# Three parts of q and k stored per channel, and a new order of the work, in a fused attention and feed-forward kernel

**Profiler page.** How to read it: one execution, slowest core, us unless ns; L and a number is a source line. 1 busy time by engine, 2 the same in 40 slices (tenths; PEclk the granted TensorE clock), 3 DMA queues, 4 the chain that set the end, 5 groups by cost and what they waited for, 6 DMA issues and landing times.

```text
span 1625.5 us, 53262 instructions
## 1 busy us (share of the span) xinstructions
PE 1489.9 (92%) x15622; PEld 983.0 (60%) x15622; DVE 1289.0 (79%) x4841; ACT 1106.2 (68%) x2666; POOL 654.4 (40%) x521
## 2 busy tenths in 40 slices
PE   4779999999999999999999999999999999999985
PEld 2346566666666666666666666566666666666654
DVE  5878888888888888888888888888888888888741
ACT  2357777777777777777777777767767776777652
POOL 3224433444443344454334444433444443444322
PEclk9989999999999999999999999999999999999997
DMA  4112222221222222122222212222221222221100
GB/s 129 57 37 67 75 75 72 65 72 39 72 76 72 73 65 73 42 69 76 72 73 65 73 45 66 75 73 72 65 73 46 65 75 73 73 64 61 56 19 17
DMA packets 120028, 105.79 MB, mean 65 GB/s; under 512 B 30004, under 2 KB 111076, under 8 KB 119992
## 3 DMA queue, kind: packets, MB, share of 16 engines
q1 hardware_dynamic: 119992, 105.33, 21.2%
HBM read 23.14 MB, written 10.91 MB: 21 GB/s over the span
## 4 chain that ended last, share of the span: by engine, by line
PE 49%; DVE 16%; SPq 15%; issue 10%; DMA 3%; POOL 3%; ACT 3%; DVEq 1%; POOLq 0%; ACTq 0%
PE bank L1088 26%; SPq L437 13%; PE slot L1037 8%; PE bank L1061 8%; DVE slot L834 8%; DMA q_aug<-max_rows 3%; POOL act_T_low L528 3%; PE bank L1080 3%; DVE row_max L834 2%; PE bank L1098 2%; DVE act_T_high L971 1%; ACT qk L607 1%; SPq L444 1%; DVE relu_T L935 1%; PE bank L1072 1%
## 5 line engine op out<-in xcount | busy, mean ns | idle before, releaser
L834 DVE CUSTOM_DVE_ANT_0 slot<-slot,dist 128x333 f32<-128x333 f32 (+1 forms) x1536 | 734.0, 531 | 70.2 <-PE slot L1037 54.6
L647 ACT ACTIVATE probsT<-slot 128x333 f32<-128x333 f32 (+1 forms) x1536 | 573.6, 439 | 79.2 <-PE slot L1042 75.2
L1037 PE MATMUL slot<-q_aug,k_aug 62*128 62x333 f16 (+1 forms) x1536 | 245.1, 314 | 32.4 <-DMA q_aug<-max_rows 21.6
L528 POOL TENSOR_TENSOR act_T_low<-relu_T,act_T_high 128x666 fp32r<-128x666 f32 x128 | 204.0, 1605 | 144.6 <-DVE act_T_high L971 84.3
L1037 PE MATMUL slot<-k_aug,q_aug 48*128 48x333 f16 (+1 forms) x1536 | 242.5, 312 | 6.0 <-DVE row_max L834 2.3
L1061 PE MATMUL bank<-probsT,v_sb 128*32 128x333 f32 (+1 forms) x3072 | 243.9, 450 | 2.6 <-DVE x2T_low L827 1.4
L834 DVE DVE_READ_ACCUMULATOR2_ANT row_max<- 128x1 f32 (+1 forms) x1536 | 215.4, 140 | 0.0
L565 POOL TENSOR_TENSOR x<-x,h_mid 128x768 f32<-128x768 f32 x32 | 58.4, 1825 | 385.2 <-DVE x L906 385.2
L1088 PE MATMUL bank<-w2T,act_T_high 128*128 128x256 f32 (+1 forms) x768 | 196.7, 294 | 15.8 <-POOL act_T_low L528 14.8
L1042 PEld LDWEIGHTS slot<-blocks 64*128 64x128 f16 (+1 forms) x3072 | 168.9, 102 | 36.3
L1088 PE MATMUL bank<-w2T,act_T_low 128*128 128x256 f32 (+1 forms) x768 | 188.0, 283 | 0.0
(11 more groups left out here) (133 smaller groups left out, 2818.0 us busy)
## 6 DMA issues: line engine op xcount, KB each, us to landing
v_sb<-v_next SPq DMA_DIRECT2D x32, 768.0 KB, 3.7
q_aug<-qk_parts SPq DMA_DIRECT2D x768, 20.8 KB, 1.9
k_aug<-qk_parts SPq DMA_DIRECT2D x768, 20.8 KB, 1.9
h_old<-h_bias SPq DMA_DIRECT2D x32, 384.0 KB, 2.6
imgA<-x_dram SPq DMA_DIRECT2D x32, 256.0 KB, 2.8
out_dram<-x SPq DMA_DIRECT2D x32, 256.0 KB
imgB<-x_dram SPq DMA_DIRECT2D x32, 128.0 KB, 2.5
q_aug<-max_rows SPq DMA_DIRECT2D x256, 2.6 KB
```

What stands on the lines that cost most here:

```text
L528: pool.tensor_tensor(act_T[1][:, m:m + 2, :], relu_T[:, m:m + 2, :], act_T[0][:, m:m + 2, :].bitcast(F32), ALU.subtract).then_inc(squares_ ...
L647: last = act.activation(probsT[0:rows(t), h % RING, t, :], slot[k][0:rows(t), i, 0:S], ACT.Exp, scale=slope(h) / UNIT)
L834: last = dve.tensor_tensor_reduce(slot[k][0:rows(t), i, 0:S], slot[k][0:rows(t), i, 0:S], dist[0:rows(t), (2 - t) * P:(2 - t) * P + S], 1. ...
L1037: last = pe.matmul(slot[k][0:rows(t), a, 0:S], lhs, rhs, start=True, stop=(what == "max"))
```

**Old kernel.**

| | before |
|---|---|
| median of 3 runs | 1624.01 us (1622.95 to 1630.74) |
| the profiled execution, its time | 1627.31 us |
| the profiled execution, its span | 1625.5 us |
| TensorE busy | 1489.9 us, 92% |
| VectorE busy | 1289.0 us, 79% |
| ScalarE busy | 1106.2 us, 68% |
| GpSimd busy | 654.4 us, 40% |
| DMA issues from `qk_parts` | 2 x 768, 20.8 KB each, 1.9 us to landing |
| chain that ended last | PE 49%, DVE 16%, SyncE's queue 15%, issue 10% |

**Computes.**

```python
h = jnp.concatenate([clip(sum(abs(conv(x))), 0, 1), txt], axis=1)   # 333 x 256
qkv = layernorm(h) @ W_qkv.T + b_qkv
scores = einsum('bhqd,bhkd->bhqk', q, k) / sqrt(16) - slope[h] * abs(i - j)
h = h + (softmax(scores) @ v) @ W_out.T + b_out
h = h + bitlinear(relu(bitlinear(layernorm(h), w_fc) + low_rank) ** 2, w_proj)
```

**Change tried.**

`qk_parts` now holds six planes for each channel instead of two parts: high, low, high of q and high, high, low of k. VectorE makes the high planes 0 and 3 as before and copies them to 2 and 4 (a new semaphore, `high_copied`); GpSimd writes 1 and 5. A group's heads now lie in 32 neighbouring partitions over both chunks, so one transfer fills all 48 rows of one operand half: four for a group where there were twelve. All of q and k must therefore be there before the first fill. SyncE's order of fills and maxima, GpSimd's order, the table `ORDER` and the banks are new too. Each half of the parts now waits until the fills of group 3 have landed.

```diff
--- before.py
+++ after.py
@@ -42,9 +42,7 @@
 
 
 HALF = P // 2
-Q_PARTS = [0, 0, 1]
-K_PARTS = [0, 1, 0]
-KPROD = HD * len(Q_PARTS)
+KPROD = 3 * HD
 BLOCKS = -(-S // HALF)
 KLIN = KPROD + 2 * BLOCKS
 KMAX = KLIN + 2
@@ -59,23 +57,25 @@
 
 
 ORDER = {
-    0: [0, 1, "empty0", "empty1", 2, "empty2", "xt0", "pv3"],
-    1: [0, 1, "empty1", "empty0", "xt1", "mt1", 2, "*scales1", "empty2", "low_bv"],
-    2: [0, 1, "otok3", "empty0", "empty1", "y2", "ont1", 2, "empty2"],
-    3: [0, 1, "qk0", "empty1", "proj0", "empty0", "*tern0", "*scales2", "qk1", "*tern1", "*split", 2, "*tern2",
-        "*high0", "empty2"],
-    4: [0, "qk2", 1, "low01", "*tern3", "empty1", 2, "empty0", "empty2", "proj1", "qk3", "mt2", "*norm2", "scale2"],
-    5: [0, 1, "empty0", "low23", "empty1", 2, "empty2", "pv0"],
-    6: [0, 1, "empty1", 2, "empty0", "empty2", "v01", "low45", "otok0", "*wo"],
-    7: [0, "*normalize2", 1, "empty1", "empty0", 2, "low67", "empty2", "*split", "x2t0", "x2t1"],
-    8: [0, 1, 2, "*edges", "*proj0", "empty0", "empty2", "*proj1", "empty1", "pv1"],
-    9: [0, 1, "empty1", "*high1", 2, "empty0", "mt3", "ffn0", "ffn1", "empty2", "w2t0", "ffn2", "w1t0"],
-    10: [0, "w1t1", 1, "empty0", 2, "empty1", "v2", "empty2", "w2t1", "ffn3", "otok1"],
-    11: [0, "*square0", 1, "empty0", 2, "empty1", "empty2", "w2t2", "*square2", "*split", "ffn4", "ffn5"],
-    12: [0, "*round2", 1, "empty1", 2, "w2t3", "*square4", "empty0", "ffn6", "empty2", "ffn7", "*square6"],
-    13: [0, 1, 2, "empty0", "w1t2", "empty2", "empty1", "*round6", "pv2", "mt0"],
-    14: [0, 1, "*norm1", "empty0", "empty1", 2, "empty2", "ont0", "y0"],
-    15: [0, 1, 2, "empty1", "w1t3", "otok2", "*normalize1", "empty0", "y1", "empty2", "*split"],
+    0: [0, "mt1", 1, "empty0", 2, "empty2", "empty1", "xt0", "pv3"],
+    1: [0, "empty0", 1, 2, "empty1", "xt1", "*scales1", "empty2", "y2", "otok3"],
+    2: [0, 1, "empty0", "empty1", 2, "empty2", "qk0", "*tern0", "ont1"],
+    3: [0, "low_bv", "empty0", 1, "qk1", 2, "*tern1", "*tern2", "empty1", "empty2", "*split", "*high0", "proj0",
+        "proj1"],
+    4: [0, 1, "empty0", 2, "empty1", "mt2", "empty2", "qk2", "qk3"],
+    5: [0, 1, 2, "empty0", "*norm2", "empty2", "empty1", "v01", "*normalize2"],
+    6: [0, 1, "*wo", "empty1", 2, "*high1", "empty0", "low01", "low23", "empty2", "pv0", "x2t0"],
+    7: [0, 1, "*scales2", "empty0", "x2t1", 2, "empty1", "low45", "otok0", "*split", "empty2", "w1t0", "*tern3",
+        "pv1"],
+    8: [0, "empty0", 1, 2, "mt3", "empty2", "empty1", "ffn0", "*edges", "ffn1"],
+    9: [0, 1, 2, "empty0", "empty2", "*proj0", "ffn2", "empty1", "otok1"],
+    10: [0, "*square0", 1, 2, "empty0", "ffn3", "empty1", "empty2", "ffn4", "v2"],
+    11: [0, 1, "*proj1", 2, "empty0", "empty1", "ffn5", "*square2", "empty2", "low67", "*round2", "*square4",
+        "scale2", "*split", "ffn6", "ffn7"],
+    12: [0, "empty0", "w2t0", 1, "empty1", 2, "empty2", "ont0"],
+    13: [0, "*square6", "mt0", "empty0", 1, "*round6", 2, "empty2", "empty1", "w2t1", "pv2"],
+    14: [0, "w2t2", "*norm1", "empty0", 1, "empty1", "w1t1", 2, "empty2", "w1t2", "y0", "*normalize1", "otok2"],
+    15: [0, "empty0", 1, "empty1", "*split", 2, "y1", "empty2", "w2t3", "w1t3"],
 }
 PART_OF = dict(xt="next", mt="own", qk="next", v="next", pv="own", otok="own", ont="own", proj="prev", x2t="prev",
                ffn="prev", y="prev")
@@ -85,8 +85,8 @@
 SQUARES = {"*square0": 0, "*square2": 2, "*square4": 4, "*square6": 6}
 PART_OF.update(pv3="prev", otok3="prev", ont1="prev", mt0="next", y2="late")
 BANK_OF = {name: k for k, names in enumerate((
-    "xt0 otok3 mt1 ont1 proj0 qk2 pv0 otok0 qk3 x2t0 ffn1 pv1 mt3 otok1 v2 ffn5 ffn6 ont0 pv2 otok2 low01 low23 low45 low67 w1t0 scale2 w2t0 w2t2 w2t3".split(),
-    "pv3 y2 xt1 qk0 qk1 proj1 mt2 v01 x2t1 ffn0 ffn2 ffn3 ffn4 ffn7 mt0 y0 y1 low_bv w1t1 w1t2 w1t3 w2t1".split(),
+    "xt0 y2 qk0 qk1 proj1 pv0 mt2 qk3 x2t1 ffn0 pv1 ffn2 ffn3 v2 ffn6 mt0 y0 y1 low01 low45 low67 w1t2 w1t3 w2t0 w2t1 w2t2 w2t3".split(),
+    "pv3 xt1 otok3 mt1 ont1 proj0 qk2 otok0 x2t0 v01 ffn1 mt3 otok1 ffn4 ffn5 ffn7 ont0 pv2 otok2 low_bv low23 w1t0 w1t1 scale2".split(),
 )) for name in names}
 PART_OF.update(low_bv="weights", low="weights", w1t="weights", scale="weights", w2t="weights")
 
@@ -239,7 +239,7 @@
         xT = pair("xT", [P, NC, SP3], F16)
         qk = sb("qk", [P, NQ, S])
 
-        qk_parts = sb("qk_parts", [P, 2, NQ, S], F16)
+        qk_parts = sb("qk_parts", [P, 6, NC, S], F16)
         q_aug = sb("q_aug", [P, PAIRS, S], F16)
         k_aug = sb("k_aug", [P, PAIRS, S], F16)
 
@@ -335,6 +335,7 @@
         h_old_loaded = sem("h_old_loaded")
         xT_high = sem("xT_high")
         high_ready = sem("high_ready")
+        high_copied = sem("high_copied")
         low_ready = sem("low_ready")
         aug_loaded = [sem(f"aug_loaded{g}") for g in range(GROUPS)]
         max_step = sem("max_step")
@@ -427,16 +428,13 @@
                 sp.dma_start(low_bT, fast_bT).then_inc(ffn_loaded, 16)
                 sp.dma_start(w2_nat[:, :, :], w_proj.rearrange("(c p) m -> p c m", p=P)).then_inc(proj_loaded, 16)
 
-            def load_aug(g, part):
-
-                half, lo = g // 2, HALF * (g % 2)
-                for aug, used, n in ((q_aug, Q_PARTS, 2 * half), (k_aug, K_PARTS, 2 * half + 1)):
-                    for i in (i for i, p in enumerate(used) if p == part):
-                        for a in range(2):
-                            row = HALF * a + HD * i
-                            sp.dma_start(aug[row:row + HD, 2 * g:2 * g + 2, :],
-                                         qk_parts[lo + 32 * a:lo + 32 * a + 32, part, n, :]).then_inc(
-                                             aug_loaded[g], 16)
+            def load_aug(g):
+
+                for aug, first in ((q_aug, 0), (k_aug, 3)):
+                    for a in range(2):
+                        src = 32 * g + HD * a
+                        sp.dma_start(aug[HALF * a:HALF * a + KPROD, 2 * g:2 * g + 2, :],
+                                     qk_parts[src:src + HD, first:first + 3, :, :]).then_inc(aug_loaded[g], 16)
 
             def load_max(name, g, it):
                 step_taken(sp, name, it)
@@ -460,40 +458,35 @@
                     sp.dma_start(out[it - 2, 0:2 * P, :].rearrange("(t p) d -> p t d", p=P),
                                  y_sb[:, 0:2, :]).then_inc(stored, 16)
                     sp.dma_start(out[it - 2, 2 * P:S, :], y_sb[0:TXT, 2, :]).then_inc(stored, 16)
-                if has("next", it):
-                    if has("own", it):
-                        scores_done(sp, it, 0)
-                    for part, ready in enumerate((high_ready, low_ready)):
-                        wait_alone(sp, ready, 2 * nxt + 1)
-                        load_aug(0, part)
                 if has("own", it):
-                    load_max("mt2", 2, it)
                     wait_alone(sp, h_bias_ready, it + 1)
                     if has("prev", it):
                         step_taken(sp, "proj1", it)
                     sp.dma_start(h_old[:, :, :], h_bias[:, :, :]).then_inc(h_old_loaded, 16)
+                    load_max("mt2", 2, it)
                 if has("next", it):
                     if has("own", it):
+                        scores_done(sp, it, 0)
+                    wait_alone(sp, high_copied, 2 * nxt + 2)
+                    wait_alone(sp, low_ready, 2 * nxt + 2)
+                    load_aug(0)
+                    if has("own", it):
                         scores_done(sp, it, 1)
-                    for part in range(2):
-                        load_aug(1, part)
-                if has("own", it):
-                    load_max("mt3", 3, it)
+                    load_aug(1)
                 if has("load", it):
                     wait_alone(sp, xn_ready, it + 2)
                     wait_alone(sp, h_bias_ready, it + 2)
                     load_text(it + 2)
+                if has("own", it):
+                    load_max("mt3", 3, it)
                 if has("next", it):
+                    load_max("mt0", 0, it)
                     if has("own", it):
                         scores_done(sp, it, 2)
-                    for part, ready in enumerate((high_ready, low_ready)):
-                        wait_alone(sp, ready, 2 * nxt + 2)
-                        load_aug(2, part)
-                    load_max("mt0", 0, it)
+                    load_aug(2)
                     if has("own", it):
                         scores_done(sp, it, 3)
-                    for part in range(2):
-                        load_aug(3, part)
+                    load_aug(3)
 
             sp.wait_ge(pads_ready, 1)
             load_images(0)
@@ -555,7 +548,7 @@
 
                 wait_alone(pool, high_ready, 2 * nxt + half + 1)
                 two = slice(2 * half, 2 * half + 2)
-                pool.tensor_tensor(qk_parts[:, 1, two, :], qk[:, two, :], qk_parts[:, 0, two, :],
```

(21 more changed lines are left out.)

**Predicted.** The prediction took TensorE, busy 92% of the span, to bound the kernel, with a wait for the row maxima's transfer to be freed. It summed 1624 - 18 - 3 + 5 = 1608 us, range 1588 to 1632 us.

**After the run.** Change in run time: +4.5%.

The changed kernel takes 1699.38 us as the median of four runs (1694.16 to 1702.92), and the kernel before takes 1625.68 us. The ratio is 1.0447, with a 95% interval of 1.0408 to 1.0486: it is slower by 74 us, far above the range that was predicted.

The account below looks back on a forecast made before the run.

Parts of the forecast that it names:

- The maxima's transfer would no longer wait behind the fills: Before the first score matmuls: fewer fills and maxima put earlier free most of a 21.6 us wait; 18 us gained.
- 3 us gained at the start: At the kernel's start, SyncE's queue fills the first operands; fewer fills there were to gain 3 us.
- The fills of group 0 would just fit: Between the second half's cast early in step 6 and use at step 8: 6.5 us needed, some 7 us there.
- 6.5 us for the way from the second half's cast to the first maxima: Cast, GpSimd subtraction of 1.45 us, four issues of 0.6 us and a landing of about 2 us: 6.5 us in all.
- the strongest way to the slow side: Group 0's fills start late, TensorE waits 1.5 us a pass: about 1650 us; chance of slower by over 0.5%: 0.17.
- The copies would cost at most 0.5 us each: One added VectorE copy of 128x666 per half, at most 0.5 us like the present cast, up to 1 us a pass.
- 5 us for the copies and for small waits of the new order: Over the whole run: 5 us given back for VectorE's copies and small waits of the new order.

Follow-up runs that it names:

- the one-input run: The changed kernel, order untouched, with the instruction for the low part of the maxima reading one tensor instead of two, so that part is zero: 1698.42 us.

**Why the prediction was wrong.**

The prediction was 1608 us, and the kernel took 1699 us against 1626 us before.

**Main cause.** The new order of the work, not the new transfers, costs the time. With the old transfers and no other change than the new order and its banks the kernel took 1717 us. About 29 us of the 74 us are one collision: in step 11 the order puts VectorE's splitting of the row maxima right behind the rounding that releases GpSimd's subtraction. Once a pass a 0.17 us instruction of VectorE then takes 1.57 us, as long as GpSimd's subtraction. With only this splitting moved ahead the kernel took 1670 us. The other 44 us come with the new order too: TensorE waits for VectorE at three more places, for the sum that VectorE makes from the attention's output (`h_mid`, 22.6 us), for the low part of the feed-forward's input (`x2T_low`, 20.8 us) and for the row maxima (35.8 us, from 8.3). The kernel before waited 21.6 us for the maxima's transfer, 14.8 us for GpSimd's subtraction and 14.5 us for VectorE's normalizing of the attention's output; some 5 us of these are left. With the new order, the splitting ahead and the old transfers the three were 21.3, 20.8 and 34.7 us, and the kernel took 1689 us. The new transfers need a new order, though: with the old one they took 1796 us.

**The maxima's transfer would no longer wait behind the fills (18 us gained).** The wait went, but the runs do not show that it went for the reason given. The 21.6 us are gone from TensorE's waits, and SyncE's queue fell from 15% to 0% of the chain that ended last. With the new order and the old twelve transfers, which SyncE still issues ahead of the maxima, the same wait was gone and the queue was at 0% as well. The new order alone is enough for it, and it was spent on the waits for VectorE.

**3 us gained at the start, where the same queue fills the first operands.** The start did get shorter, but not by the fills. The first scores with the maxima subtracted ran at 61.4 us where it had been 65.8 us, at 59.9 us with the new order and the old transfers, and at 66.3 us with the new transfers and nearly the old order.

**The fills of group 0 would just fit.** Right for this order: TensorE waits 3.8 us for them in the whole run. The prediction had 6.5 us for the way from the second half's cast to the first maxima, though the terms that it names add up to 6.4 us. In the trace the four transfers were issued from 777.14 to 779.74 us, landing takes 2.3 us, and TensorE begins step 8 at 781.86 us. How tight that is was seen when the attention-times-v matmuls of step 7 were moved to step 8 (with the projections taken first in step 3): the wait grew to 82.6 us and the kernel took 1778 us. With nearly the old order and the new fills it was 87.4 us and 1796 us. This was the strongest way to the slow side that the prediction named; it describes these two kernels, not the one that was made.

**The copies would cost at most 0.5 us each.** Right: 0.34 us each. With 11 us of them taken off VectorE, which took 10 us off GpSimd as well, the kernel gained 4.5 us.

**5 us for the copies and for small waits of the new order.** This is the step that failed. It was a guess about a table whose every line had changed, and no row was read for it. In its place the trace has 107.7 us of waits for VectorE, and a lower clock that cost 16 us more. Two things would have hinted at it. VectorE was busy 79% of the span, so a denser stretch soon becomes a queue: in the changed kernel it works from 817.0 to 827.1 us with no wait for another engine that the trace lists, through the splitting of q and k, both projections, the statistics and v. When the projections were put first in that stretch, the wait for `h_mid` went and the wait for the maxima rose by 23 us (1681 us in all); VectorE's lateness only changed its name. And the rounding in front of GpSimd's subtraction, with a short VectorE instruction behind it, stood in the table to be read.

**What a waiting TensorE costs.** The prediction counted waits alone. Behind the collision the granted clock fell from 1.00 to 0.75 and 0.57 in stretches of 2.5 us, and 24 matmuls took 3.55 us where 1.89 us is usual, 16 us over the run. With the collision gone these matmuls were back at 243.9 us, as before.

**Open.** In the kernel with the collision removed, TensorE is idle for 27 us more than before and busy for 16 us more at a granted clock of 1.00 in the loop. Its matmuls are no longer than before: count times mean, added up over all groups, gives about 4794 us before and 4785 us here, a sum from rounded means. So they overlap less; which breaks between them do that was not found. The table of the order and the banks were always changed together, so their shares are not known. Nor was it tried which places in the order would make the new transfers pay: three attempts at moving an entry gave 1670, 1681 and 1778 us.

**What to carry to other kernels.**

A change that frees one wait and comes with a new order is two changes; price the order by itself, above all the stretch where the second busiest engine has most to do, and run it alone. Where TensorE waits behind VectorE, do not place a short VectorE instruction from SBUF to SBUF right behind the one that releases a long GpSimd instruction: ahead of it, it cost 0.17 us here, and behind it 1.57 us, as long as GpSimd needed. A wait that is gone does not show which part of the change took it away; look for it in a run that has the other part alone. If a wait for an engine that is behind is taken away by reordering that engine's own work, look for it under the next name before believing in a gain.

**What the runs showed of the hardware.**

A VectorE instruction of 12 elements a partition, from SBUF to SBUF, took 1.57 us instead of 0.17 us when it began 0.05 us after a GpSimd subtraction, and it ended with it. It was so with two inputs (1.58 us at most) and with one f32 input (1.59 us at most), and a cast of 666 elements took 1.99 us instead of 0.50 us. Taking scores from PSUM was not slowed. In the changed kernel one such instruction began at 795.01 us, in the middle of GpSimd's second subtraction (794.20 to 795.77 us), and took 0.54 us; the mean of all is 0.53 us.

```profile
795.01 0.54 DVE L827 CUSTOM_DVE_ANT_0 slot<-slot,dist 128x333 f32<-128x333 f32 x1
```

It also works the other way: GpSimd's subtraction of q and k, which starts just after VectorE's new copy of 0.34 us, went from 1.45 to 1.60 us, and with the copy cut to one element it took 1.44 us.

The Trainium skill, "SBUF — State Buffer", section "Terms", says that VectorE and GpSimd share one pair of SBUF ports, which is locked for a whole instruction, and that the loser is blocked fully. By that rule the trace agrees: the held instruction ends with GpSimd's, 792.68 + 1.57 = 794.25 us against 792.63 + 1.57 = 794.20 us. The same page of the Trainium skill, section "Who interferes with whom", counts VectorE instructions with two SBUF inputs and those in a two-port mode as takers of the pair. The first kind is the held instruction of the changed kernel; the one-input run, at 1.59 us, would fit the second, but no trace here shows the mode.
